# Choosing the PSUM bank of a projection job by the job that left it earliest, and moving the gate's turns two free slots later

## What was changed

A job's first piece no longer takes the bank other than the last one given out. It takes, of the banks that no unfinished job holds, the one whose last job ended first (`self.fin` numbers the jobs in the order in which they end). And for each chunk of the gate, the first turn and the store of the high half move from the fifth to the seventh free slot, the second turn from the seventh to the ninth, and the logits from the ninth to the eleventh. The four VectorE steps that they depend on stay in the first four.

```diff
             for k in range(4):
                 self.slots[free[k]].items.append(("gdve", ch, k))
-            self.slots[free[4]].items.append(("Y", 0, ch, 0))
-            self.slots[free[4]].items.append(("gst", ch))
-            self.slots[free[6]].items.append(("Y", 1, ch, 0))
-            self.slots[free[8]].items.append(("G", 0, ch, 0))
+            self.slots[free[6]].items.append(("Y", 0, ch, 0))
+            self.slots[free[6]].items.append(("gst", ch))
+            self.slots[free[8]].items.append(("Y", 1, ch, 0))
+            self.slots[free[10]].items.append(("G", 0, ch, 0))
...
-        holder, running, lastbank, end_slot = [None, None], set(), 1, {}
+        holder, running, end_slot = [None, None], set(), {}
...
                 if it[3] == 0:
-                    k = 1 - lastbank
-                    if holder[k] in running:
-                        k = 1 - k
-                    assert holder[k] not in running
+                    k = min((k for k in range(2) if holder[k] not in running),
+                            key=lambda k: self.fin.get(holder[k], -1))
                     self.bank[jb], self.prev[jb] = k, holder[k]
                     holder[k] = jb
-                    lastbank = k
                     running.add(jb)
```

## The program it belongs to

```python
# x: [2, 8192, 1024]; 16 heads of 64; 8 experts, 1024 -> 4096 -> 1024
xn = layernorm(x)
# attention (causal)
q, k, v = split(xn @ w_qkv)
attn = softmax(where(causal, q @ k.T / sqrt(1024), -1e30))
a = (attn @ v) @ w_o
# expert layer, each token to one expert
xr = xn * rsqrt(mean(xn * xn) + 1e-6) * rms_w
s = softmax(xr @ gate_w.T)
e = argmax(s)
f = (silu(xr @ W1[e] + b1[e]) @ W2[e] + b2[e]) * max(s)
out = x + a + f
```

## Where the time went without the edit

| | before |
|---|---|
| median of three runs | 2588.8 us |
| profiled execution's own time | 2595.78 us |
| its span, slowest core | 2594.2 us |
| spans of the 8 cores | 2531.0 to 2594.2 us |
| mean granted TensorE clock of the 8 cores | 0.944 to 0.955 |
| PE (TensorE) busy | 2187.2 us (84%) |
| ACT (ScalarE) busy | 1456.8 us (56%) |
| DVE (VectorE) busy | 700.3 us (27%) |

### One profiled run, no edit

One profiled execution on the slowest core, in us unless ns is written; L12 is line 12 of the kernel. 1 busy time (PEld: TensorE's weight loads), 2 busy tenths in 40 slices (PEclk: granted clock), 3 DMA queues, 4 the chain that ended last, 5 costly groups with the idle time before them and its releaser, 6 DMA issues. The chain is left out here.

```text
span 2594.2 us, 67264 instructions; the slowest of 8 cores (2531.0 to 2594.2 us)
## 1 busy us (share of the span) xinstructions
PE 2187.2 (84%) x26536; PEld 1463.0 (56%) x26536; DVE 700.3 (27%) x1795; ACT 1456.8 (56%) x1989; POOL 400.2 (15%) x472
## 2 busy tenths in 40 slices
PE   2768888888998999999999886988779778779997
PEld 2555655555665656666666544755446555556653
DVE  3446515445435313232242212000000000000006
ACT  3556787676776877888888897322223222223320
POOL 0000000000000210000000101333223223223321
PEclk9889999999999999999999998999889989889998
DMA  6545599988776999887777432298885898872119
GB/s 170 166 152 179 149 160 161 211 210 193 177 165 162 229 197 184 166 186 169 178 174 168 151 75 41 61 242 210 214 190 150 199 225 233 200 152 49 32 53 353
DMA packets 111830, 436.90 MB, mean 168 GB/s; under 512 B 36128, under 2 KB 36880, under 8 KB 84776
## 3 DMA queue, kind: packets, MB, share of 16 engines
q0 software_dynamic: 63792, 222.80, 44.3%
q1 hardware_dynamic: 47736, 209.80, 25.7%
HBM read 900.91 MB, written 118.75 MB: 393 GB/s over the span
## 5 line engine op out<-in xcount | busy, mean ns | idle before, releaser
L634 ACT ACTIVATE apt<-pss 128x1024 bf16<-128x1024 f32 (+1 forms) x1120 | 1096.4, 1010 | 293.9 <-PE pss L511 239.0
L1072 ACT ACTIVATE mhs<-mph,mb 128x128 bf16<-128x128 f32 x736 | 247.5, 368 | 648.5 <-PE mph L1001 586.7
L1001 PE MATMUL mph<-mxt,pool 128*128 128x128 bf16 x5888 | 385.8, 228 | 72.7 <-ACT mhs L1072 46.9
L1001 PEld LDWEIGHTS mph<-mxt,pool 128*128 128x128 bf16 x5888 | 365.2, 103 | 104.2 <-issue 88.6
L564 PE MATMUL psj<-pool 128*128 128x128 bf16 x4096 | 315.2, 226 | 46.2 <-ACT pool L655 24.0
L556 PE MATMUL psj<-pool 128*128 128x512 bf16 x1024 | 297.4, 389 | 34.2 <-DVE pool L698 11.2
L564 PEld LDWEIGHTS psj<-pool 128*128 128x128 bf16 x4096 | 243.6, 101 | 132.4 <-issue 131.6
L398 POOL DMA_DIRECT2D w1qb<-w1q x128 | 68.1, 532 | 1246.6 <-PE pso L530 1246.3
L530 PE MATMUL pso<-avp,apt 128*128 128x65 bf16 x4352 | 230.3, 195 | 20.6 <-issue 11.8
L1021 PE MATMUL mpy<-mw,mhs 128*128 128x512 bf16 x736 | 189.6, 417 | 67.0 <-DMA mw<-w2q,mwh 64.0
L511 PE MATMUL pss<-aqt,akt 64*128 64x512 bf16 (+3 forms) x1280 | 218.7, 357 | 29.7 <-ACT apt L634 28.9
(11 more groups left out here) (125 smaller groups left out, 1518.8 us busy)
## 6 DMA issues: line engine op xcount, KB each, us to landing
pool<-xnt_sp SPq DMA_DIRECT2D x96, 1024.0 KB, 8.6
w1qb<-w1q POOLq DMA_DIRECT2D x128, 512.0 KB, 8.5
pool<-x_str SPq DMA_DIRECT2D x96, 512.0 KB, 4.6
xnt_sp<-pool SPq DMA_DIRECT2D x16, 1024.0 KB, 7.1
ysort_sp<-pool SPq DMA_DIRECT2D x23, 512.0 KB
out<-pool SPq DMA_DIRECT2D x16, 512.0 KB
pool<-wp POOLq DMA_DIRECT2D x8, 768.0 KB, 16.4
xsort_sp<-OT SPq DMA_DIRECT2D x23, 256.0 KB, 9.3
```

What stands on the lines that cost most here:

```text
L634: s.activation(PT[u % NPT][:].rearrange("p (h q) -> p h q", h=2)[:, :, 0:n], ps_s[u % 2][:].rearrange("p (h q) -> p h q", h=2)[:, :, 0:n], ...
L1001: ins = t.matmul(ps_h[nh % 4][:, 0:128], w1s[q][:, dc * 1024 + ffc * 128:dc * 1024 + ffc * 128 + 128], xsT[b % 2][:, dc * 128:(dc + 1) * 128],
L1072: s.activation(hsl[q][:, ffc * 128:(ffc + 1) * 128], ps_h[nh % 4][:, 0:128], AF.Silu, bias=b1blk[b % 2][:, q * 8 + ffc:q * 8 + ffc + 1]).t ...
```

## Forecast, written ahead of the run

TensorE was taken to bound the kernel where the change acts. Removed waits of 12.5, 14 and 3 us made 29.5; with about 5 given back, some 25 us remained: 2588.8 - 25 = 2564 us, range 2545 to 2586.

## Measured

The kernel now needs 0.67% less time.

The changed kernel takes 0.9933 of the time before, with a 95% interval of 0.9906 to 0.9961. The medians of 14 runs each are 2569.84 and 2593.06 us. In some executions the cores of one die have a lower granted clock and the time is longer: the ratio leaves these out, the medians do not, and in the second trace of the changed kernel (the last experiment) cores 4 to 7 had 0.88 to 0.90 against 0.94 on cores 0 to 3, so that this pair of traces is read on cores 0 to 3 alone. From 2593.06 us the ratio is 17.4 us (10 to 24 us by the interval).

The account below looks back on a forecast made before the run.

Parts of the forecast that it names:

- The wait of the gate's first turn for VectorE's subtraction: Gate's first turn, 600 to 800 us: later turns remove about 12.5 of 14.6 us in 16 TensorE waits.
- Three quarters of the waits for evictions between 400 and 1000 us: Projection jobs following a short job inside a K or V job: bank rule removes about 14 of 18.2 us.
- 3 us outside: K jobs' waits for V evictions outside 400 to 1000 us: perhaps 3 of 7.2 us go.
- the four waits in the forecast's sum: Eviction waits between 400 and 1000 us, 6.0 + 5.3 + 4.8 + 2.1 = 18.2 us, three quarters expected to go.
- 5 us given back as waits for the exponentials: TensorE in attention: the same stream asks for its buffers sooner, so about 5 us return as waits for exponentials.
- The rest reaches the end: Expert part starts when attention ends, with no work added, so some 25 us of gain reach the end time.
- The strongest way to the slower side: Shifted G and Y jobs delay VectorE's evictions for K, V, T: about 2600 us; slower by over 1%, chance 0.05.

Follow-up runs that it names:

- the last experiment: Kernel before and changed kernel both run once more, unedited, on one chip; time 0.994 of before (0.9883 to 0.9997).

## Afterwards

### Why the prediction was nearly right, and which of its terms were not

The main cause of the measured 0.9933 is this: TensorE lost 33.7 us of short waits in the attention part (mean of the eight cores) and got 15.1 us back as gaps within its own stream of matmuls, in which it waits for late loads of its instructions. All 67 of these gaps of more than 1 us up to the gate's last product end 0.6 to 1.7 us after a 16 KB packet of the instruction queue has ended. The expert part therefore starts 16.1 us earlier, at 1589.0 instead of 1605.1 us, and takes no less time than before (957.4 and 960.5 us). The prediction said 2564 us, in a range of 2545 to 2586, from a gain of 25 us; the median is 2569.84 us, and the ratio gives 17.4 us (10 to 24 by its interval), so the time lay in the range and the gain was forecast too large.

- *The wait of the gate's first turn for VectorE's subtraction, 12.5 us to be removed.* Right, and a little small: 14.6 us went, all of it. With the gate's jobs shifted alone it was also 0.0, and with the bank rule alone it stayed, at 16.3 us.
- *Three quarters of the waits for evictions between 400 and 1000 us, 14 us, and 3 us outside, to be removed by the bank rule.* The mechanism was right and the size too small. Up to the gate's last product they fell from 15.0 to 2.4 us, and behind it from 12.4 to 5.9, in sum 19.1 us. A job no longer starts in the bank of the K or V that has just ended. One of the four waits in the forecast's sum did not fall: V jobs waiting for K evictions had 4.8 us before and 5.8 after on core 3, and that is most of what is left behind the gate. Ahead of 400 us nothing went (K jobs' waits for V evictions are 3.6 us on core 3 before and after).
- *5 us given back as waits for the exponentials.* This step failed, in its mechanism and in its size. The waits for the exponentials were 26.4 us before and 26.9 after. What came back were gaps in the middle of runs of matmuls: 7.6 to 19.3 us up to the gate's last product, 13.4 to 16.8 us behind it. On core 5 all seven gaps of over 1 us between 400 and 600 us end 1.2 to 1.6 us after a 16 KB packet of the instruction queue. When the weight casts (copies from DRAM to DRAM) were moved out of this stretch, which took the DMA share to 0.40 and 0.45, the gaps fell to 1.1 us in the kernel before and 1.7 in the changed one, and the change then moved the expert part by 32.2 us instead of 16.1. When both kernels were run again on one chip, the gaps were 8.3 and 19.5 us up to the gate's last product (cores 0 to 3).
- *The rest reaches the end.* Right: the gain at the start of the expert part, 16.1 us, and the 17.4 us of the ratio agree within its interval of 10 to 24 us. In the one pair of traces the mean of the eight cores' spans is 13 us shorter (2562.5 and 2549.5 us).
- *The strongest way to the slower side, late evictions because of the shifted jobs.* It did not happen. VectorE's evictions made one new wait, of a Y for a Q's eviction (3.4 us on core 3), a part of what is left, 2.4 us in the mean of the cores.

In sum 33.7 us were removed where 29.5 were forecast, and 15.1 came back where 5 were; the first error made good a part of the second, and that the time came out this close is in part luck.

Three things are not shown. The first is why there are more gaps after the change. The DMA share of that stretch rose from 0.82 to 0.91 (mean of the cores), but the share alone does not order the runs: with the bank rule alone the gaps were 16.0 us at 0.86, and in the kernel before on a second occasion 10.6 us at 0.87. A load that lands while TensorE waits for an eviction anyway costs nothing, so that the removed waits may have hidden late loads; no run separates the two. Nor is it shown why the DMA engines are busier (83.5 to 90.6% on core 5 between 400 and 745 us, with 5% more bytes in the same time); some of that is the same work in less time. The second is what delays a load: its packet itself takes much the same (1.07 us before, 1.10 after in the mean), and the start of a load's request is in no record. The third is the share of each part in the end time: alone each gave a ratio of 0.9894, with intervals of 0.985 to 0.994, and both together 0.9933 on another occasion, so the parts can be told apart by their waits only. Up to the gate's last product the bank rule alone took 13.1 us of waits away and 8.4 us of gaps came, and the shift alone took 12.0 away and 4.5 came.

### What to carry to other kernels

With two banks and jobs that can overlap, hand out the bank whose last job ended first; strict alternation gives a job the bank of the long job that has just ended, each time a short one ran beside it. Put a job whose operands come from a busy in-order engine a slot or two later than the first place where they could be ready. Before adding up short waits of a stretch as gain, look at its DMA share and at the gaps inside runs of matmuls for which the profile shows no cause ("issue"). Here, at a share of 0.8 to 0.9, they took back 11.7 of 27.2 us; at 0.40 to 0.45 they took back 0.6 of 29.3 us. And set the gaps beside the packets of the instruction queue, both in the same time (from the start of the span), before naming their cause.

### What the runs showed of the hardware that was not expected

TensorE's own instruction stream can run dry for 1 to 4.3 us at a time when the DMA engines are loaded. Over the eight traces here, from 400 us to the expert part, 928 of 930 gaps of more than 1 us for which the profile shows no cause end 0.5 to 1.8 us after the end of a 16 KB packet on the instruction queue q8, the median about 1.4 us. Per 100 us of a stretch, in the mean of the cores, these gaps and the shorter ones made 0.3 to 0.5 us at a DMA share of 0.40 to 0.45, 1.6 to 2.2 us at 0.73 to 0.76, 2.0 us at 0.82, 2.7 to 4.2 us at 0.86 to 0.88, 5.2 us at 0.91 to 0.92, and 4.8 to 5.6 us at 0.97. The granted clock was not what differed: it was 0.99 and 0.98 on core 3 between 400 and 775 us before and after. The packets of the instruction queue are only 0.7% of the DMA engines' time. The Trainium skill, "DMA: Bandwidth & Descriptors", section "Queues, rings and completion order", says that each DMA engine takes turns between its queues, a whole packet at a time; a load that has to wait for the packets of other queues would fit that, and no run here shows the turns themselves.
